# The tree layer's masks come out of Silu, and its output products change their shape

## The chip, the cores and the metric

One core of one Trainium2 chip runs the whole kernel in one launch. The metric is the device time of one execution in microseconds. Five engines take part, each with a queue that it works off strictly in order: TensorE (PE; PEld is its weight load), VectorE (DVE), ScalarE (ACT), GpSimd (POOL) and SyncE (SP, which here only issues DMAs). They wait for each other through semaphores.

## What the kernel computes

Eight batches of 512 tokens with 256 features pass two layers, each of the form `x + s * g` on a normalised x:

- Layer 0: s is attention with 16 heads, g the Silu of a mixture of 64 experts.
- Layer 1: s is a selective scan (512 inner channels, 16 states each), g the Silu of a tree layer.

The tree layer is what the change touches. Eight trees of depth 7 have 127 inner nodes and 128 leaves each:

```python
logits = x @ W_in.T + b_in                      # per tree 255 nodes
decisions = (logits > 0)
acts = silu(logits)
current = 0                                     # walk down, 7 levels
for d in range(7):
    moves = decisions[current]
    current = (current - (2**d - 1)) * 2 + moves + 2**(d+1) - 1
    dmap += one_hot(current)                    # the 8 nodes on the token's path
out = (acts * dmap) @ W_out.T
```

So only the 8 nodes on each token's path keep their activation.

## The kernel before

**One order for all engines.** `in_order(E)` (L148 to L493) writes the work down once; run with each engine's object in the place of E, it gives that engine's instructions in the same order. After layer 0's routing and experts come the 8 batches of the scan, 64 steps each. A step issues `ssm_step` (DVE: the scan L1551 and, where DVE does it, the product with C at L1556), then filler work, `ssm_mid` (ACT: the exponential for the next scan step, "decay", L1159, into one of two PSUM banks in turn), then filler again. The filler `filling()` is a generator: attention of batch b, the trees of batch b-1, attention of b+1 and so on. Each `yield` names the units that the piece before it is worth; a step takes 3.65 units (`FILL_PER_STEP`), less what the scan's side work (input projections, convolution, gates, output) is worth, and 1.8 (`FILL_PER_LAST`) once all attention is done. So in the steady part one tree phase lies between two attentions, and in the last stage the trees of batches 6 and 7 lie among scan steps alone.

**A tree phase (`trees(b)`, L188).** PE turns x (L1705), ACT copies it to SBUF (`xT1`, L1071). Then for r = 0 to 9 come `tree_a(r)` and `tree_b(r)`:

- `tree_a`: PE forms the logits of tree r, the leaves into bank 1, the inner nodes into bank 0 (L1930; each half is two fp32 products of 512 columns, and each fp32 product shows as two records). It then forms the path product of the inner nodes of tree r-1 into bank 2 (L1940): a bf16 matrix with +1 where the path to a node goes right at an ancestor and -1 where it goes left, times the 0/1 decisions. DVE makes the leaves' mask of tree r-2.
- `tree_b`: ACT takes the Silu of the leaves' logits, then of the inner nodes' (L1083, into `act_sb`); the second also waits for the decisions. DVE makes the decisions of tree r (L1493) and the inner nodes' mask of tree r-1 (L1505: 1 where the path product reaches the node's number of right turns, times the Silu). PE forms the output product of tree r-2 (L1959): four products of 512 columns that accumulate feature-major into banks 3 and 4, one per 128 features. It then forms the path product of the leaves of tree r-1.

At the end ACT copies the feature-major output (L1089), PE turns the x of attention b+2 into banks 2 and 3 (`att_begin`, L1736), turns the output back by token with eight transposes into banks 0 and 1 (L1971), and ACT takes its Silu as the gate g (L1095). The v products of attention b+2 follow (L1744).

**Weights** arrive by SP in rings of four trees; `tree_a` and `tree_b` issue the later ones, the out weights at `tree_b(r)` for tree r+1.

**ACT's tables.** Silu and Exp lie in different sets: ACT shows a table load before the first of either kind that follows the other, two per tree.

Of the kernel before, what the change touches and what calls it, by code (L numbers as in the profile page):

```python
# [55 lines left out]
BIG = 3.0e38  # L56
GONE = 65536.0
# [14 lines left out]
class Parts:  # L72
# [33 lines left out]
    def tree_a(self, b, r): pass  # L106
    def tree_b(self, b, r): pass
    def tree_o(self, b): pass
# [39 lines left out]
def in_order(E):  # L148
# [39 lines left out]
    def trees(b):  # L188
# [307 lines left out]
def build_program(nc, X, Wq, Wk, Wv, Wpost, gateT, gate_bias, w_gate, w_up, w_down, ln_gb, WinT, WxT, WdtT,  # L496
                  WoutT, chan, A_log, alpha, ffn_WinT, ffn_b, ffn_WoutT, path, need, tri, glt, slot_base, table_const, out):
# [25 lines left out]
    need_sb = sb("need_sb", [P, 2])  # L523
# [85 lines left out]
    act_sb = AT[:, 4:8, :]  # L609
# [3 lines left out]
    oT = AT[:, KC:2 * KC, :]  # L613
# [26 lines left out]
    W_FIRST, W_SMALL, W_ATT, W_SSM = 16 * 5, 16 * 8, 16 * 7, 16 * 4  # L640
# [9 lines left out]
    def stats_ssm(b):  # L650
# [25 lines left out]
    (tree_tr, tree_xT, tree_logit, tree_act, tree_dec, tree_path, tree_mask, tree_proj, tree_oT, tree_turn, tree_g1) = (sem("tree_" + n) for n in (  # L676
        "tr", "xT", "logit", "act", "dec", "path", "mask", "proj", "oT", "turn", "g1"))
# [70 lines left out]

    def att_place(n):

        return n // PAIR_STEPS, n % PAIR_STEPS // 2, n % 2
# [4 lines left out]
    def _(sp):  # L756
# [5 lines left out]
        class Sync(Parts):  # L762
            def loads(self):
# [10 lines left out]
                for dst, src in ((stage[:, 0:P], tri), (stage[:, P:3 * P], path), (need_sb[:, :], need), (ffn_b_sb[:, :], ffn_b),  # L774
# [131 lines left out]
    def _(act):  # L906
# [7 lines left out]
        class Scalar(Parts):  # L914
# [66 lines left out]
            def att_begin(self, b):  # L981
                for c in range(KC):
# [4 lines left out]
                    act.copy(xaT[:, c, :], bank[2 + c][:, :]).then_inc(att_xT, 1)  # L987
# [78 lines left out]
            def tree_begin(self, b):  # L1066
                for c in range(KC):
                    w.wait_ge(tree_tr, 2 * b + c + 1)
                    w.wait_ge(att_postmm, TILES * attended(b))
                    w.wait_ge(tree_turn, 2 * b)  # L1070
                    act.copy(xT1[:, c, :], bank[c][:, :]).then_inc(tree_xT, 1)  # L1071

            def tree_b(self, b, r):

                if r >= TREES:
                    return
                for half, m in ((1, P), (0, INNER)):
                    k = 2 * (r % 2) + half
                    w.wait_ge(tree_logit, 2 * (b * TREES + r) + 2 - half)
                    if half == 0:  # L1080
                        w.wait_ge(tree_dec, b * TREES + r + 1)
                    w.wait_ge(tree_mask, 2 * (b * TREES + r - 2) + half + 1 if r >= 2 else 2 * b * TREES)
                    act.activation(act_sb[0:m, k, :], bank[half][0:m, :], ACT.Silu,  # L1083
                                   bias=ffn_b_sb[0:m, 2 * r + half:2 * r + half + 1]).then_inc(tree_act, 1)

            def tree_o(self, b):
                w.wait_ge(tree_proj, 2 * TREES * (b + 1))
                for c in range(KC):
                    act.copy(oT[:, c, :], bank[3 + c][:, :]).then_inc(tree_oT, 1)  # L1089

            def tree_g(self, b):
                for j in range(2):
                    w.wait_ge(tree_turn, 2 * b + j + 1)
                    w.wait_ge(ssm_fin, 3 * TILES * b)
                    act.activation(g1[:, 2 * j:2 * j + 2, :].rearrange("p a b -> p (a b)"), bank[j][:, :], ACT.Silu).then_inc(tree_g1, 1)  # L1095
# [87 lines left out]
    def _(dve):  # L1183
# [38 lines left out]
        class Vector(Parts):  # L1222
# [12 lines left out]
            def first_end(self):  # L1235
                w.wait_ge(w_small, W_SMALL)
                dve.tensor_copy(tri_sb[:, :], stage[:, 0:P]).then_inc(dve_tri, 1)
                dve.tensor_copy(path_sb[0:INNER, :], stage[0:INNER, P:3 * P]).then_inc(dve_path, 1)
# [8 lines left out]
            def att_step(self, b, n):  # L1247
# [12 lines left out]
                if at == LAG_AV:  # L1260
# [3 lines left out]
                    if b >= 2:  # L1264
                        w.wait_ge(tree_turn, 2 * (b - 1))
# [831 lines left out]
```

## Time and profile before

| | us |
|---|---|
| median of 3 runs | 2780.19 (2778.13 to 2783.05) |
| span of the profiled execution, first to last instruction | 2757.0 |
| mean granted clock of TensorE | 0.937 of full |
| tree phases of batches 0 to 5, start to end | 727-833, 1035-1115, 1313-1393, 1600-1673, 1883-1949, 2164-2234 |
| tree phases of batches 6 and 7 (last stage) | 2443-2558, 2561-2686 |

The profiled execution has its span alone; no time of its own beside it is given, and the median of the runs lies 23.2 us above the span. "Busy" is the share of time in which an engine executes. Matmul records are pipelined, so that one that is listed with 0.6 us follows the next at shorter distance. A wait belongs to the instruction that waited and names what it waited for.

### The profile page before, as it was taken

The page shows a single profiled execution, that of the slowest core. Times are in us where ns is not written, and L with a number is a line of the kernel's source. Part 1 is how long each engine was busy: PE and PEld are TensorE (multiplying, and loading weights), DVE is VectorE, ACT ScalarE, POOL GpSimd, SP SyncE. Part 2 cuts the span into 40 slices and gives each one's busy share as a digit, 9 for nine tenths or more (in the row PEclk, how much of TensorE's full clock was granted, in tenths as well). Part 3 has the DMA queues.
Part 4 walks back from the last instruction along what each step waited for, and adds up shares of the span by engine and source line. Part 5 has one row for each costly group of instructions (what it writes and reads, how often), then busy time and mean ns, then how long its engine had stood idle before and what let it go on. Part 6 is the DMA issues. An engine that isn't in the chain of part 4 may idle for free.

```text
span 2757.0 us, 37611 instructions
## 1 busy us (share of the span) xinstructions
PE 2292.6 (83%) x12740; PEld 1332.1 (48%) x12744; DVE 1964.3 (71%) x2958; ACT 1810.2 (66%) x3324; POOL 1738.5 (63%) x1416
## 2 busy tenths in 40 slices
PE   5776889999588989898988898989898889977771
PEld 4444567775334554455444454445444544543331
DVE  5779855543347886787678766876777678879898
ACT  3556834446267876787677866786678578855752
POOL 1000064516747997788688868886987598755565
PEclk9898999999799999999999999999999999988895
DMA  5000178865535676565655565447544754476776
GB/s 155 24 20 5 38 205 241 244 204 87 94 89 116 135 153 143 113 121 124 141 113 107 113 158 110 99 102 178 103 99 87 167 114 99 99 168 139 177 164 148
DMA packets 282048, 344.44 MB, mean 125 GB/s; under 512 B 66175, under 2 KB 211534, under 8 KB 281856
## 3 DMA queue, kind: packets, MB, share of 16 engines
q0 software_dynamic: 84080, 175.67, 34.7%
q1 hardware_dynamic: 175264, 144.80, 18.1%
q10 hardware_dynamic: 22512, 21.57, 2.3%
q8 instruction: 102, 1.67, 0.3%
q14 instruction: 90, 0.74, 0.1%
HBM read 198.23 MB, written 26.80 MB: 82 GB/s over the span
## 4 chain that ended last, share of the span: by engine, by line
PE 28%; ACT 12%; issue 11%; DVE 11%; POOL 11%; DMA 1%; POOLq 0%; DVEq 0%; ACTq 0%
POOL arena L1676 5%; PE bank L1930 5%; DVE bank L1551 4%; PE bank L1959 4%; PE bank L1802 3%; PE bank L1795 3%; PE bank L1751 3%; PE bank L1852 2%; ACT Pr L1034 2%; POOL acc_sb L1654 2%; PE bank L1814 2%; POOL arena L1682 2%; ACT bank L1159 2%; ACT PT L1016 2%; POOL arena L1692 2%
## 5 line engine op out<-in xcount | busy, mean ns | idle before, releaser
L1676 POOL TENSOR_TENSOR arena<-arena 128x512 f32<-128x512 f32 x512 | 873.6, 1783 | 31.0 <-DVE arena L1542 31.0
L1654 POOL DMA_INDIRECT acc_sb<-ybuf,slot_idx x256 | 422.4, 1650 | 142.5 <-DMA ybuf<-arena 61.0
L1251 DVE TENSOR_REDUCE negmax<-bank 128x1 f32<-128x512 f32 x512 | 341.2, 679 | 239.6 <-PE bank L1795 239.1
L1159 ACT ACTIVATE bank<-arena,A_sb 128x512 f32<-128x512 f32 x512 | 354.4, 695 | 192.5 <-DVE arena L1556 166.2
L1682 POOL TENSOR_TENSOR arena<-arena 128x512 f32<-128x512 f32 x192 | 296.7, 1545 | 247.1 <-DVE arena L1551 246.7
L1034 ACT ACTIVATE Pr<-bank,negmax 128x512 f32<-128x512 f32 x512 | 359.2, 702 | 124.8 <-DVE negmax L1251 124.1
L1551 DVE TENSOR_TENSOR_SCAN bank<-bank,arena 128x512 f32<-128x512 f32 x320 | 390.4, 1220 | 31.6 <-ACT bank L1159 22.2
L1802 PE MATMUL bank<-ident,Pr 128*128 128x128 f32 x2048 | 343.8, 292 | 81.4 <-ACT PT L1016 80.5
L1802 PEld LDWEIGHTS bank<-ident,Pr 128*128 128x128 f32 x2048 | 230.6, 145 | 322.3 <-ACT PT L1016 189.1
L1016 ACT COPY PT<-bank 128x512 f32<-128x512 f32 x512 | 303.7, 593 | 122.5 <-PE bank L1802 106.6
L1795 PE MATMUL bank<-Kp,Qp 64*128 64x512 f32 x1024 | 308.7, 681 | 77.4 <-ACT Pr L1034 61.6
L1692 POOL DMA_DIRECT2D arena<-arena x255 | 282.6, 1108 | 127.1 <-DVE arena L1556 126.7
L1814 PE MATMUL bank<-PT,V_sb 128*64 128x128 f32 x4096 | 288.6, 284 | 4.5 <-ACT PT L1016 4.1
L1814 PEld LDWEIGHTS bank<-PT,V_sb 128*64 128x64 f32 x4096 | 225.4, 140 | 99.0 <-issue 92.5
L1551 DVE TENSOR_TENSOR_SCAN arena<-bank,arena 128x512 f32<-128x512 f32 x192 | 232.4, 1210 | 23.3 <-ACT bank L1159 17.7
L1556 DVE TENSOR_TENSOR arena<-bank,arena 128x512 f32<-128x512 f32 x320 | 221.1, 691 | 11.0
L1645 POOL DMA_INDIRECT arena<-rows,arena x128 | 129.2, 1009 | 104.9 <-DVE arena L1443 47.7
L1795 PEld LDWEIGHTS bank<-Kp,Qp 64*128 64x128 f32 x1024 | 81.5, 194 | 134.4 <-ACT Pr L1034 98.5
L1852 PE MATMUL bank<-Wpost_sb,AT 128*128 128x256 f32 x512 | 121.5, 398 | 22.9 <-DVE AT L1266 20.8
L1904 PE MATMUL bank<-arena 128*128 128x256 f32 x512 | 125.6, 389 | 10.7 <-DVE arena L1465 10.7
L1751 PE MATMUL bank<-xaT,Wq_sb 128*128 128x512 f32 x256 | 127.9, 623 | 3.4 <-ACT Pr L1034 3.0
L1630 POOL MEMSET arena<- 128x3840 f32 x1 | 3.3, 3300 | 192.0 <-PE bank L1878 192.0
(218 smaller groups left out, 3910.2 us busy)
## 6 DMA issues: line engine op xcount, KB each, us to landing
arena<-arena POOLq DMA_DIRECT2D x255, 512.0 KB, 5.3
arena<-bc_dram SPq DMA_DIRECT2D x256, 256.0 KB, 3.8
ybuf<-arena ACTq DMA_DIRECT2D x64, 256.0 KB, 4.3
arena<-in_w_gate SPq DMA_DIRECT2D x64, 128.0 KB, 3.2
arena<-in_w_up SPq DMA_DIRECT2D x64, 128.0 KB, 4.0
arena<-in_w_down SPq DMA_DIRECT2D x64, 128.0 KB, 4.7
arena<-in_X SPq DMA_DIRECT2D x8, 512.0 KB, 8.7
s_sb<-in_X SPq DMA_DIRECT2D x8, 512.0 KB, 6.2
```

Source lines behind the costliest of these rows:

```text
L1016: act.copy(PT[:, m % RING_P, :, :].rearrange("p a b -> p (a b)"), bank[PROBT][:, :]).then_inc(att_pt, 1)
L1034: act.activation(Pr[:, m % RING_P, :], bank[m % RING_S_ATT][:, :], ACT.Exp, bias=negmax[:, m % RING_STAT:m % RING_STAT + 1], accum_out=row ...
L1159: act.activation(bank[DECAY[g % 2]][:, :], dt_sb[:, size_slot(b, cb), :], ACT.Exp, scale=A_sb[:, cb, n:n + 1]).then_inc(ssm_decay, 1)
L1251: dve.tensor_reduce(negmax[:, m % RING_STAT:m % RING_STAT + 1], bank[m % RING_S_ATT][:, :], AX.X, ALU.max, negate=True).then_inc(att_max, 1)
L1551: dve.tensor_tensor_scan(v if c_by_pool(m) else decay, decay, v, 0.0, ALU.mult, ALU.add).then_inc(ssm_scan, 1)
L1654: pool.indirect_dma_start(acc_sb[:, i, :], None, ybuf, bass.IndirectOffsetOnAxis(ap=slot_idx[:, b * TILES + i, k:k + 1], axis=0), bounds_c ...
L1676: pool.tensor_tensor(st_sb[:, g % RING_S, :], u_sb[:, size_slot(b, cb), :], B_sb[:, load % RING_BC, :], ALU.mult).then_inc(ssm_input, 1)
L1682: pool.tensor_tensor(v, v, C_sb[:, load % RING_BC, :], ALU.mult).then_inc(ssm_c_pool, 1)
L1692: pool.dma_start(whole(xy[:, b % 2, cb - PAIR_CB + 1:cb + 1, :]), whole(st_sb[:, first:first + PAIR_CB, :]), accum_op=ALU.add).then_inc(ss ...
L1795: pe.matmul(bank[m % RING_S_ATT][:, :], Qp[own, p % 2, i * P:(i + 1) * P], Kp[own, p // 2 % 2, :], start=True, stop=True).then_inc(att_sco ...
L1802: ins = pe.transpose(bank[PROBT][:, c * P:(c + 1) * P], Pr[:, m % RING_P, c * P:(c + 1) * P], ident[:, :])
L1814: ins = pe.matmul(bank[AV][j * HD:(j + 1) * HD, i * P:(i + 1) * P], V_sb[:, c, g * HD:(g + 1) * HD], PT[:, (m + j) % RING_P, c, :], start= ...
```

## The change

- The path matrix holds +2^100 and -2^100 instead of 1 and -1, and a 128th row takes 2^100 off for each right turn. That row is multiplied by 1: the inner half's bias has a very large number in row 127, so that the decision there is always 1. For a node on the path the column's sum is 0, for any other it is a negative multiple of 2^100.
- The path product is accumulated onto the logits in their PSUM bank. The Silu of that sum plus bias is the masked activation, and ACT writes it directly into `masked`. The masks on DVE, `need_sb` with its load and `act_sb` go.
- Logits rotate over three banks. Per tree the order is `tree_inner(r)` (inner logits), `tree_out(r)` (decisions of r; output product of r-1), `tree_leaves(r)` (leaf logits, both path products of r, both Silus of r).
- The output product takes the masked values as weights and the out weights as the moving side: eight products of 256 columns, by token, into banks 3 and 4. The copies L1089 and the transposes L1971 go, and the gate's Silu reads banks 3 and 4.
- `att_begin` turns into banks 0 and 1 and no longer waits for the copies. The v products wait for `att_s` and, in bank 3, for the gate's first Silu.

```diff
@@ in_order, trees(b)
-        for r in range(TREES + 2):
+        for r in range(TREES):
             if 0 <= r - READY_AT < 2 and b + 2 < NB:
                 E.att_ready(b + 2, r - READY_AT)
-            E.tree_a(b, r)
-            yield 3.0 if r < TREES else 0.4
-            E.tree_b(b, r)
-            yield 3.0 if r >= 2 else 0.4
+            E.tree_inner(b, r)
+            yield 1.6
+            E.tree_out(b, r)
+            yield 2.8 if r else 0.4
+            E.tree_leaves(b, r)
+            yield 1.8
+        E.tree_out(b, TREES)
+        yield 2.8
...
-        E.tree_o(b)
@@ banks of the logits
+    def logit_bank(r, half):
+        return bank[(2 * r + half) % RING_LOGIT]
@@ SP
-            def tree_a(self, b, r):
+            def tree_inner(self, b, r):
                 if r >= 1 and r + RING_W - 1 < TREES:
                     self.tree_w(b, "in", r + RING_W - 1)
-            def tree_b(self, b, r):
+            def tree_out(self, b, r):
                 if 2 <= r + 1 < TREES:
                     self.tree_w(b, "out", r + 1)
@@ ACT
-            def tree_b(self, b, r):
...
+            def tree_leaves(self, b, r):
+                for half, m in enumerate((INNER, P)):
                     k = 2 * (r % 2) + half
...
+                    w.wait_ge(tree_path, 2 * (b * TREES + r) + half + 1)
+                    w.wait_ge(tree_proj, 2 * (b * TREES + r - 2) + half + 1 if r >= 2 else 2 * b * TREES)
...
+                    act.activation(masked[k][0:m, :], logit_bank(r, half)[0:m, :], ACT.Silu,
                                    bias=ffn_b_sb[0:m, 2 * r + half:2 * r + half + 1]).then_inc(tree_act, 1)
-            def tree_o(self, b):
...
-                    act.activation(g1[:, 2 * j:2 * j + 2, :].rearrange("p a b -> p (a b)"), bank[j][:, :], ACT.Silu).then_inc(tree_g1, 1)
+                    act.activation(g1[:, 2 * j:2 * j + 2, :].rearrange("p a b -> p (a b)"), bank[3 + j][:, :], ACT.Silu).then_inc(tree_g1, 1)
@@ DVE
-            def tree_a(self, b, r):
-                if r >= 2:
-                    self.mask(b, r - 2, 1)
-
-            def tree_b(self, b, r):
+            def tree_out(self, b, r):
                 if r < TREES:
-                    w.wait_ge(tree_logit, 2 * (b * TREES + r) + 2)
+                    w.wait_ge(tree_logit, 2 * (b * TREES + r) + 1)
...
-                    dve.tensor_scalar(dec_sb[0:INNER, r % 2, :], bank[0][0:INNER, :], ffn_b_sb[0:INNER, 2 * r:2 * r + 1], 0.0,
+                    dve.tensor_scalar(dec_sb[:, r % 2, :], logit_bank(r, 0)[:, :], ffn_b_sb[:, 2 * r:2 * r + 1], 0.0,
                                       ALU.add, ALU.is_gt).then_inc(tree_dec, 1)
-                if 1 <= r <= TREES:
-                    self.mask(b, r - 1, 0)
@@ PE
             def att_begin(self, b):
...
-                        ins = pe.transpose(bank[2 + c][:, i * P:(i + 1) * P], s_sb[:, b % 2, i, c * P:(c + 1) * P], ident[:, :])
+                        ins = pe.transpose(bank[c][:, i * P:(i + 1) * P], s_sb[:, b % 2, i, c * P:(c + 1) * P], ident[:, :])
             def att_v(self, b, i):
                 bk = 2 + i // 2
                 w.wait_ge(att_xT, 2 * (b + 1))
+                w.wait_ge(att_s, TILES * b)
+                if b >= 2 and i // 2:
+                    w.wait_ge(tree_g1, 2 * (b - 2) + 1)
             def logits(self, b, r, half):
...
+                w.wait_ge(tree_act, 2 * b * TREES + max(2 * r + half - RING_LOGIT + 1, 0))
+                for c in range(KC):
+                    ins = pe.matmul(logit_bank(r, half)[:, :], tree_in[r % RING_W][half][:, c, :], xT1[:, c, :], start=(c == 0), stop=False,
+                                    skip_group_check=True)
+                ins.then_inc(tree_logit, 1)
             def path(self, b, r, half):
                 w.wait_ge(tree_dec, b * TREES + r + 1)
...
+                pe.matmul(logit_bank(r, half)[:, :], path_sb[:, half * P:(half + 1) * P], dec_sb[:, r % 2, :], start=False, stop=True,
+                          skip_group_check=True).then_inc(tree_path, 1)
+            def tree_inner(self, b, r):
+                self.logits(b, r, 0)
+            def tree_leaves(self, b, r):
+                self.logits(b, r, 1)
+                for half in range(2):
+                    self.path(b, r, half)
+            def tree_out(self, b, r):
+                q = r - 1
...
+                for half, m in enumerate((INNER, P)):
+                    k = 2 * (q % 2) + half
+                    w.wait_ge(tree_act, 2 * (b * TREES + q) + half + 1)
+                    for i in range(TILES):
+                        ins = pe.matmul(bank[3 + i // 2][:, i % 2 * DM:(i % 2 + 1) * DM], masked[k][0:m, i * P:(i + 1) * P], tree_out[q % RING_W][half][0:m, :],
+                                        start=(q == 0 and half == 0 and i % 2 == 0), stop=(q == TREES - 1 and half == 1), skip_group_check=True)
+                    ins.then_inc(tree_proj, 1)
-            def tree_g(self, b):
...
@@ host_layout
-            path[up, col] = 1.0 if v == 2 * up + 2 else -1.0
-            need[col % P, col // P] += v == 2 * up + 2
+            path[up, col] = OFF_PATH if v == 2 * up + 2 else -OFF_PATH
+            path[INNER, col] -= OFF_PATH * (v == 2 * up + 2)
...
+        ffn_b[INNER, 2 * r] = BIG
```

## Rows read from the trace of the kernel before

**Rows 1.** Busy us, share of the span, instructions of each engine: the page, part 1.
```profile
...
PE 2292.6 (83%) x12740; PEld 1332.1 (48%) x12744; DVE 1964.3 (71%) x2958; ACT 1810.2 (66%) x3324; POOL 1738.5 (63%) x1416
...
```

**Rows 2.** Stages: window, length, busy us (instructions) per engine, clock, DMA share, GB/s.
```profile
...
1883.00:1949.00 66.00, 62.59 (x171) 28.48 (x169) 47.83 (x70) 48.89 (x62) 41.61 (x36) 1.00 0.69 160
...
2443.00:2570.00 127.00, 91.40 (x212) 39.00 (x210) 109.40 (x142) 81.86 (x110) 69.43 (x63) 0.86 0.69 155
...
```

**Rows 3.** Waits of PE, 1000 to 2260 us: total us, times, longest.
```profile
...
PE bank L1795 <- ACT Pr L1034: 30.8, 19, 7.7
...
PE bank L1940 <- DVE Pr L1505: 12.7, 11, 2.2
...
PE bank L1930 <- ACT AT L1083: 6.7, 4, 2.8
PE bank L1930 <- ACT AT L1071: 4.5, 5, 1.6
...
PE bank L1736 <- ACT AT L1089: 1.2, 5, 0.2
...
```

**Rows 4.** Waits of PE in batch 0's tree phase, 720 to 850 us.
```profile
...
PE bank L1940 <- DVE Pr L1505: 7.1, 3, 4.5
...
```

**Rows 5.** Timeline of PE: start, duration us, instruction, records, idle time before it.
```profile
...
1872.76 3.62 PE L2027 MATMUL bank<-WoutT_sb,arena 128*128 128x256 f32 x16
1876.22 3.62 PE L1852 MATMUL bank<-Wpost_sb,AT 128*128 128x256 f32 x16
...
1912.64 3.60 PE L1959 MATMUL bank<-Pr,V_sb 127*128 127x512 f32 x8
1916.08 0.38 PE L1940 MATMUL bank<-PT,path_sb 127*128 127x512 bf16 x1
1916.30 3.60 PE L1930 MATMUL bank<-AT,Qp 128*128 128x512 f32 x8
...
1947.97 1.09 PE L1971 MATMUL bank<-ident,AT 128*128 128x128 f32 x8
1948.95 3.72 PE L1744 MATMUL bank<-Wv_sb,xaT 128*128 128x256 f32 x16
...
```

**Rows 6.** Source view of L2027, 1840 to 1895 us: durations in ns.
```profile
...
L2027 PEld LDWEIGHTS bank<-WoutT_sb,arena x32: 190/190/190, 1872.5 to 1882.7; 128*128 128x128 f32 x32
...
```

**Rows 7.** Timeline of ACT, last stage: a break between two decays.
```profile
...
2487.42 1.28 ACT L1083 ACT_TABLE_LOAD   x1
2488.72 1.27 ACT L1083 ACTIVATE AT<-bank,ffn_b_sb 128x512 f32<-128x512 f32 x2
2490.00 1.28 ACT L1159 ACT_TABLE_LOAD   x1
2491.30 1.30 ACT L1159 ACTIVATE bank<-arena,A_sb 128x512 f32<-128x512 f32 x2
...
```

**Rows 8.** Timeline of DVE during the same break.
```profile
...
2487.76 0.74 DVE L1493 TENSOR_SCALAR PT<-bank,ffn_b_sb 127x512 bf16<-127x512 f32 x1
2488.42 0.74 DVE L1505 SCALAR_TENSOR_TENSOR Pr<-bank,need_sb,AT 127x512 f32<-127x512 f32 x1
2489.08 1.22 DVE L1551 TENSOR_TENSOR_SCAN bank<-bank,arena 128x512 f32<-128x512 f32 x1
2490.33 0.69 DVE L1556 TENSOR_TENSOR arena<-bank,arena 128x512 f32<-128x512 f32 x1
2492.02 1.23 DVE L1551 TENSOR_TENSOR_SCAN bank<-bank,arena 128x512 f32<-128x512 f32 x1 [1.00 <-ACT bank L1159]
...
```

**Rows 9.** Waits of DVE, last stage, 2443 to 2686 us.
```profile
...
DVE bank L1551 <- ACT bank L1159: 6.1, 8, 2.0
...
DVE Pr L1505 <- PE bank L1940: 2.4, 4, 0.8
...
DVE PT L1505 <- PE bank L1940: 1.3, 2, 0.9
...
```

**Rows 10.** Waits of PE, last stage, 2443 to 2686 us.
```profile
...
PE bank L1995 <- DVE arena L1517: 5.0, 2, 3.3
...
```

More of the change, by code:

```diff
@@ L56 @@
 BIG = 3.0e38
+OFF_PATH = 2.0 ** 100
+RING_LOGIT = 3
 GONE = 65536.0
@@ L675, in build_program @@
     tree_in_w, tree_out_w = sems("tree_in_w", RING_W), sems("tree_out_w", RING_W)
-    (tree_tr, tree_xT, tree_logit, tree_act, tree_dec, tree_path, tree_mask, tree_proj, tree_oT, tree_turn, tree_g1) = (sem("tree_" + n) for n in (
-        "tr", "xT", "logit", "act", "dec", "path", "mask", "proj", "oT", "turn", "g1"))
+    (tree_tr, tree_xT, tree_logit, tree_act, tree_dec, tree_path, tree_proj, tree_g1) = (sem("tree_" + n) for n in (
+        "tr", "xT", "logit", "act", "dec", "path", "proj", "g1"))
     b_in, c_in, bc_out, alpha_ok = sems("b_in", RING_BC), sems("c_in", RING_BC), sem("bc_out"), sem("alpha_ok")
@@ L773, in loads @@
                 load_x(3)
-                for dst, src in ((stage[:, 0:P], tri), (stage[:, P:3 * P], path), (need_sb[:, :], need), (ffn_b_sb[:, :], ffn_b),
+                for dst, src in ((stage[:, 0:P], tri), (stage[:, P:3 * P], path), (ffn_b_sb[:, :], ffn_b),
                                  (ln_gb_sb[:, :, :], ln_gb), (chan_sb[:, :, :], chan), (A_sb[:, :, :], A_log), (alpha_sb[:, :], broadcast(alpha, 1))):
@@ L986, in att_begin @@
                         w.wait_ge(tree_proj, 2 * TREES * (b - 1))
-                    act.copy(xaT[:, c, :], bank[2 + c][:, :]).then_inc(att_xT, 1)
+                    act.copy(xaT[:, c, :], bank[c][:, :]).then_inc(att_xT, 1)
             def att_v(self, b, i):
@@ L1928, in logits @@
-                w.wait_ge(tree_act, 2 * (b * TREES + r) - half)
+                w.wait_ge(att_s, TILES * attended(b))
+                w.wait_ge(tree_act, 2 * b * TREES + max(2 * r + half - RING_LOGIT + 1, 0))
                 for c in range(KC):
-                    ins = pe.matmul(bank[half][0:m, :], tree_in[r % RING_W][half][:, c, 0:m], xT1[:, c, :], start=(c == 0), stop=(c == KC - 1))
+                    ins = pe.matmul(logit_bank(r, half)[:, :], tree_in[r % RING_W][half][:, c, :], xT1[:, c, :], start=(c == 0), stop=False,
+                                    skip_group_check=True)
@@ L1931, in logits @@
                 ins.then_inc(tree_logit, 1)
             def path(self, b, r, half):
-                m = (INNER, P)[half]
                 w.wait_ge(tree_dec, b * TREES + r + 1)
-                w.wait_ge(tree_xT, 2 * (b + 1))
-                w.wait_ge(tree_mask, 2 * (b * TREES + r) + half)
                 w.wait_ge(dve_path, 1)
-                w.wait_ge(att_s, TILES * attended(b))
-                pe.matmul(bank[2][0:m, :], path_sb[0:INNER, half * P:half * P + m], dec_sb[0:INNER, r % 2, :], start=True, stop=True).then_inc(tree_path, 1)
@@ L1942, in tree_a @@
-            def tree_a(self, b, r):
-                if r < TREES:
-                    for half in (1, 0):
-                        self.logits(b, r, half)
-                if 1 <= r <= TREES:
-                    self.path(b, r - 1, 0)
-            def tree_b(self, b, r):
-                q = r - 2
-                if q >= 0:
-                    w.wait_ge(tree_out_w[q % RING_W], 32 * ((b * TREES + q) // RING_W + 1))
-                    w.wait_ge(att_at, HEADS // 2 * attended(b))
-                    w.wait_ge(att_s, TILES * attended(b))
-                    for half, m in enumerate((INNER, P)):
-                        k = 2 * (q % 2) + half
-                        w.wait_ge(tree_mask, 2 * (b * TREES + q) + half + 1)
-                        for c in range(KC):
-                            ins = pe.matmul(bank[3 + c][:, :], tree_out[q % RING_W][half][0:m, c * P:(c + 1) * P], masked[k][0:m, :],
-                                            start=(q == 0 and half == 0), stop=(q == TREES - 1 and half == 1))
-                        ins.then_inc(tree_proj, 1)
-                if 1 <= r <= TREES:
-                    self.path(b, r - 1, 1)
```

78 lines of the change are left out of this document (22 added, 56 removed).

## The prediction

> **What bounds the kernel now.** I read the page's busy times first [rows 1]: PE is busy 83% of 2757.0 us, no other engine over 71%. The table of stages [rows 2] splits that. In a tree phase of the steady part (1883 to 1949 us, batch 4) PE is busy 62.59 of 66 us at full granted clock: the phase is a queue of matmuls with 3.4 us of holes. In the last stage, with no attention left, PE falls to 91.40 of 127 us (2443 to 2570) while DVE has 109.40: there the scan on DVE sets the end, and the trees of batches 6 and 7 ride along. So the change has two prices, one on PE for the phases of batches 0 to 5 and one on DVE for those of batches 6 and 7. PE's waits say which holes the trees make [rows 3, 4]; the timelines give each step's length in line [rows 5 to 8]; the waits of the last stage say what ends DVE's idle time there [rows 9, 10].
>
> **PE, batches 1 to 5.** Between 1000 and 2260 us lie five tree phases. The waits of tree products in them [rows 3] are L1940 for a mask 12.7, L1930 for a Silu 6.7, L1930 for the x copy L1071 4.5, L1736 for the copies of the feature-major output 1.2: 25.1 us. Behind each phase stand the eight transposes of L1971, started at 1947.97 with the next product at 1948.95 [rows 5]: 0.98 us, 4.9 in five phases. That is 30.0 in all. The x copy stays.
>
> The output products become eight of 256 columns instead of four of 512. Four of 512 take 1912.64 to 1916.08, 3.44 us. Eight fp32 products of 256 columns with their own weight loads are there already, L2027: 1872.76 to 1876.22, 3.46 us [rows 5]. So the swap costs 0.02 per tree, and I put it at nothing; cover gone, it would be the extra weight loads (a rival below). The path product keeps its 0.22 (1916.08 to 1916.30), with 128 instead of 127 rows. The decision with one row more, the bias table and the dropped small load at the start cost nothing on any path: the instruction counts do not change, and the load stands among the first weights.
>
> The Trainium skill (Perfetto Trace Analysis, section "Identifying the Most-Contended Engine") speaks against the swap: matmul busy time misjudges TensorE, and the busy share of weight loads is one of the measures to go by, which the change raises from the 48% of [rows 1]. The trace agrees about the 83% (in-line times are below the durations), but L2027, with a load of 0.190 before each of its products [rows 6], shows loads at that density hidden.
>
> What PE waits for afterwards, none of it in this trace, so estimates from near rows:
> - The first decision of a phase: only logits(0,1), 1.72 us (half of 3.44), lies between logits(0,0) and the path product. The decision takes 0.66 [rows 8], but can stand behind a scan of 1.22. Between 0 and 2, I take 1 per phase: 5.
> - The end of a phase: product 7 follows path(7) at once and waits for a Silu of 0.64 [rows 7] and the hand-over: 0.75. The v products wait for a copy of Silu's size, no longer covered by the transposes: 0.9. Their second half waits for the gate's Silu from bank 3: 0.4. Bounds 1 to 4; I take 2.05 per phase: 10.
> - In the middle, a product waiting for Silu(r-1) when ACT stands in a decay: bounds 0 and 48 (the slower rival); I take 3.
>
> The x copy's 4.5 is outside this account on both sides. Net: 30.0 - 4.5 - 18 = 7.5 us. Not all of it reaches the end: right behind the phase the first scores wait for the softmax, with 30.8 us on L1795 for L1034 in these phases [rows 3], a chain over DVE and ACT that starts when the scan steps let it. I let it take a third: 5 us remain. Bounds: -5 (loss) to 24.
>
> **Batch 0.** L1940 waits 7.1 us for masks there [rows 4]. Other waits (the scan's input chain) lie in the same stretch, so I keep 3 of it (0 to 8).
>
> **DVE, last stage.** One mask takes 0.66 us in line (2488.42 to 2489.08 [rows 8]); two per tree, 16 trees: 32 x 0.66 = 21.1 us less. But DVE is not simply busy. ACT leaves the decays for the Silus with two table loads: from the load at 2487.42 to the end of the decay at 2491.30 + 0.65 it is 4.53 us [rows 7]. Decays are two ahead, so DVE has two scan steps of 1.22 + 0.69 = 1.9 us and whatever else is queued. In this break it had a decision and a mask beside them (2487.76 and 2488.42), and still idled 1.00 at 2492.02 [rows 8]; over the stage this idle time is 6.1 us [rows 9]. Take the mask out of the break and the break does not get shorter: DVE idles 0.66 more. Of a tree's two masks one falls in the break and one outside it, so I count half: 16 x 0.66 = 10.5 us gained, with bounds of 0 (both masks were cover) and 21.1 (neither). The waits of masks for path products, 2.4 + 1.3 = 3.7 us [rows 9], go. New is that a Silu waits for the path product: whatever holds PE is handed to ACT and so to the decays. PE is held by the scan's own products, L1995 5.0 us [rows 10]; I charge 3 (0 to 8). Sum: 10.5 + 3.7 - 3 = 11.2 us. The stretch behind 2686 us is scan alone and stays.
>
> The Trainium skill (ScalarE: Activation LUTs, section "What ACT_TABLE_LOAD costs") gives 1283 ns for a load and about 1380 ns of drain beside it. The load's time agrees with the 1.28 here; the drain does not appear, since the Silu starts at 2488.72, 1.30 after the load, and the next load right at the Silus' end [rows 7]. With two uncovered drains of 1.38 in 16 breaks the last stage would come out 44 us longer than I sum it, 2805 in all; the rows exclude it, and I give it no chance.
>
> **Queues that the moves pass.** On SP the out weights are issued at the same call but used one tree earlier: two trees, about 15 us, of lead instead of three; no PE wait of the trees names these loads, and I charge nothing (if a load came late, it would be PE's next hole). POOL gets nothing new. ACT's Silus now come as a pair behind the path products, with the second kind of decay queued behind them: that is the last stage's charge above. DVE's decision waits for one logits product instead of two, so DVE is held for 1.72 us less per tree, off the path in the steady part. The v products' wait for the gate's Silu holds the whole of PE's queue, which the 0.4 prices.
>
> **The sum.** 5 + 3 + 11.2 = 19.2 us off the span of 2757.0: 2737.8. The three runs have a median of 2780.19, 23.2 above that span; I carry these 23.2 along: 2761.
>
> **Rivals.**
> - All of it counts: masks were no cover (21.1 + 3.7), the middle waits and the break add nothing, batch 0 gives 7, the steady phases 13. 45 us: 2735. For it: DVE is the busiest engine of the last stage in [rows 2]. Against it: the idle time of [rows 9] exists with the masks in place.
> - Nothing is left: the break swallows both masks, the softmax chain behind each phase swallows the phases' gain, 3 us remain: 2777. For it: 4.53 against two steps of 1.9, and L1795's 30.8. Against: some trees have their masks outside the break, and batch 0's wait is long.
> - Slower: the new order is only one tree deep. Product r-1 waits for Silu(r-1), which now waits for path(r-1); before, products ran two trees behind. Cover is path 0.22 + logits 1.72 = 1.94 us; a Silu that starts at once is done after about 1.1. So it decides when ACT comes to the Silu more than about 0.85 us late, as it does if one table load of 1.28 isn't run ahead of the wait, or if a decay that waits for DVE stands before it. At 1 us per tree, 48 trees in batches 0 to 5 cost 48, less 23 of gains: +25, 2805. Against: ACT's work per tree (2 loads 2.57, 2 Silus 1.27, decays 1.2) is 5.0 of PE's 7.6, and the load at 2487.42 starts without waiting for the Silu's data.
> - The eight extra weight loads of a tree (four more fp32 products, two passes) are not hidden. At 0.19 each [rows 6] they cost 1.5 per tree, 73 over 48 trees, less the gains: 2834. For it: PE's load path is busy 48% already. Against it: L2027's pace in [rows 5].
>
> **How the numbers follow.** Forecast 0.50, all 0.17, nothing 0.18, one-deep 0.13, bare weight loads 0.02. About 0.2%, 5.6 us, is what a measurement of this kernel can tell from no change: faster is below 2774.6, which holds the first two, 0.67; the third is the same, 0.18; slower 0.15. The likeliest case alone spans 2751 to 2771. With the ends of the unknown costs, 2742 to 2786 leaves out a third of "all" and most of "one-deep", under 0.2.
>
> **What would show it.** In the profile after: no rows for masks, feature-major copies or turn transposes; output products in groups of sixteen records every 3.46 us; DVE's idle time before scans for ACT in the last stage grown from 6 to about 17 us, and the stretch from the start of batch 6's trees to the end shorter by some 11 from 314; a wait of about 0.75 on PE before product 7 of each phase, and hardly any before products 0 to 6. Wrong would be: waits of output products for Silu in every tree; output products at over 3.6 us; DVE idle in the last stage grown by 20 or not at all; or phases that end earlier with a first score that starts no earlier.

## The result and the profile after

The changed kernel takes 2735.71 us (median of 4 runs, 2729.36 to 2737.45) against 2779.16 for the kernel before (4 runs, 2767.21 to 2783.05): ratio 0.9851, 95% interval 0.983 to 0.9872, by that ratio some 41 us faster (the medians are 43.5 apart). In a second measurement it was 2725.8 against 2773.7, ratio 0.9838 (0.982 to 0.9856), 45 us by the ratio. The direction was forecast, the size was not: 19 us were forecast, and the time lies below the range.

The page of the changed kernel, part 1 (columns as in [rows 1]): DVE has 80 us less, PE 12 us less, weight loads 92 us more.

```profile
PE 2280.7 (83%) x13155; PEld 1424.3 (52%) x13192; DVE 1884.1 (69%) x2830; ACT 1796.4 (66%) x3310; POOL 1738.2 (64%) x1416
```

The stages (columns as in [rows 2]): batch 4's tree phase, and the beginning of the last stage. PE is busy 65.96 of 70 us in the first; weight loads went from 28.48 to 42.98.

```profile
1871.00:1941.00 70.00, 65.96 (x236) 42.98 (x239) 41.15 (x62) 51.45 (x65) 48.52 (x43) 0.98 0.69 155
2430.00:2557.00 127.00, 90.60 (x258) 50.57 (x260) 104.37 (x131) 84.44 (x114) 73.24 (x67) 0.84 0.71 162
```

PE's waits from 1010 to 2240 us, the same five tree phases as [rows 3]. L1774 are scores, L1938 output products, L1727 v products, L1907 logits. Where the rows of [rows 3] that the trees make had 25.1 us, the last five rows here have 13.5: 3.3 for the Silus, 3.2 and 3.0 for the x copies of attention and trees, 1.5 for the gate, and 2.5, once, for `s_sb`, the attention's result, for which logits now wait. The scores' wait for the softmax fell from 30.8 to 21.8. Other waits of the attentions grew, though: PE's idle time in them, all waits together, went only from 132.9 to 131.2 us (second traces of both kernels, five stretches from the first v product to the next x copy of the trees).

```profile
PE bank L1774 <- ACT Pr L1040: 21.8, 18, 5.1
PE bank L1774 <- ACT Qp L1008: 7.7, 3, 4.7
...
PE bank L1938 <- ACT Pr L1086: 3.3, 5, 0.7
PE bank L1727 <- ACT xaT L993: 3.2, 5, 0.7
PE bank L1907 <- ACT AT L1076: 3.0, 3, 1.6
...
PE bank L1907 <- DVE s_sb L1266: 2.5, 1, 2.5
...
PE bank L1727 <- ACT g L1093: 1.5, 3, 0.5
```

PE at the end of batch 4's phase. Output products come in sixteen records per 3.46 us (1925.47 to 1928.93), as L2027 in [rows 5] had it; no product waits for a Silu but the last one (0.65), and the v products wait 0.73 for the x copy.

```profile
1925.47 3.62 PE L1938 MATMUL bank<-V_sb,Pr 127*128 127x256 f32 x16
1928.93 1.88 PE L1907 MATMUL bank<-AT,xaT 128*128 128x512 f32 x4
1930.64 0.59 PE L1914 MATMUL bank<-PT,path_sb 128*128 128x512 bf16 x2
1931.89 1.97 PE L1938 MATMUL bank<-xaT,Pr 127*128 127x256 f32 x8 [0.65 <-ACT Pr L1086]
...
1937.19 3.90 PE L1727 MATMUL bank<-Wv_sb,xaT 128*128 128x256 f32 x16 [0.73 <-ACT xaT L993]
```

DVE's waits in the last stage, 2430 to 2669 us, as [rows 9]: the waits of masks are gone, the wait of scans for ACT grew from 6.1 to 26.4 us (22.6 in the second trace).

```profile
DVE bank L1531 <- ACT bank L1157: 26.4, 14, 5.5
DVE arena L1516 <- ACT arena L1135: 2.8, 2, 2.3
```

### The profile page after: what moved, and what is told of

Read it like the earlier page. It is cut to its first block, busy times and chain, and to the rows that moved or that the text cites. A ratio compares the mean times of both kernels' runs of the same rounds, so it can differ in the third digit from the quotient of the medians.

```text
span 2732.1 us, 38184 instructions
## 1 busy us (share of the span) xinstructions
PE 2280.7 (83%) x13155; PEld 1424.3 (52%) x13192; DVE 1884.1 (69%) x2830; ACT 1796.4 (66%) x3310; POOL 1738.2 (64%) x1416
## 4 chain that ended last, share of the span: by engine, by line
PE 24%; POOL 18%; issue 12%; DVE 9%; ACT 9%; DMA 1%; POOLq 0%; another core or an unknown queue 0%; DVEq 0%; SPq 0%; ACTq 0%
POOL arena L1656 7%; POOL acc_sb L1634 5%; PE bank L1938 4%; PE bank L1907 4%; DVE bank L1531 3%; POOL arena L1662 3%; POOL arena L1672 3%; PE bank L1831 2%; PE bank L1774 2%; PE bank L1781 2%; PE bank L1793 2%; PE bank L1734 2%; ACT Pr L1040 2%; ACT bank L1157 1%; PE bank L1985 1%
## 5 line engine op out<-in xcount | busy, mean ns | idle before, releaser
L1774 PE MATMUL bank<-Kp,Qp 64*128 64x512 f32 x1024 | 305.4, 674 | 70.2 <-ACT Pr L1040 59.5
L1774 PEld LDWEIGHTS bank<-Kp,Qp 64*128 64x128 f32 x1024 | 80.3, 191 | 126.3 <-ACT Pr L1040 87.5
L1485 DVE TENSOR_SCALAR PT<-bank,ffn_b_sb 128x512 bf16<-128x512 f32 x64 | 47.8, 747 | 113.7 <-PE bank L1907 113.7
```

What stands on the lines that cost most here:

```text
L1774: pe.matmul(bank[m % RING_S_ATT][:, :], Qp[own, p % 2, i * P:(i + 1) * P], Kp[own, p // 2 % 2, :], start=True, stop=True).then_inc(att_sco ...
```

## The experiments

All times are set against runs of the kernel before on the same chip. The table gives the stretches of each trace: from the start to the first x copy of tree phase 0, from there to that of phase 1, on to that of phase 6, and to the end; and the span.

| kernel | ahead of the trees | batch 0 | batches 1 to 5 | last stage | span |
|---|---|---|---|---|---|
| before | 725.6 | 308.9 | 1409.8 | 312.8 | 2757.0 |
| before_again | 742.3 | 306.8 | 1406.8 | 312.8 | 2768.7 |
| changed | 742.1 | 299.8 | 1388.2 | 302.0 | 2732.1 |
| after_again | 738.4 | 298.1 | 1386.5 | 297.2 | 2720.2 |
| masks_only | 746.5 | 295.6 | 1388.1 | 302.0 | 2732.2 |
| token_only | 742.0 | 309.2 | 1403.7 | 312.3 | 2767.2 |
| nomask_old_order | 740.4 | 315.2 | 1454.7 | 309.1 | 2819.4 |
| nomask_three_deep | 743.4 | 305.8 | 1393.7 | 289.5 | 2732.5 |
| pad_pe | 743.4 | 305.0 | 1411.9 | 302.1 | 2762.4 |
| dve_steady | 743.2 | 296.2 | 1394.9 | 302.1 | 2736.4 |
| dve_last | 743.0 | 302.0 | 1389.5 | 340.2 | 2774.7 |
| dve_last_masksize | 741.6 | 295.6 | 1387.1 | 313.0 | 2737.3 |
| tail_tuned | 747.3 | 300.0 | 1373.3 | 292.9 | 2713.5 |

**The two kernels once more.** A profiled execution's time lies some 2 us above its span (2734.21 and 2732.1 for the changed kernel, 2770.52 and 2768.7 for before_again), so all but some 2 of the 23.2 us between the first trace of before and its runs were time inside an execution.

> The kernel before, unchanged, for a second trace. Its profiled execution of the first time (span 2757.0) lay 10 to 26 us under its other runs. Theory A: what differs between executions is one event outside the changed code, a stop of PE of 10 us or more in the experts' stage between 340 and 400 us, which the first trace of before lacks and the trace of after has; then a slower execution of before has that stop too, its first scan step starts at 800 us or later instead of 789.6, and from there on it takes the same 1967 us. Theory B: executions differ by the granted clock along the way; then the first scan step starts within 5 us of 789.6 and the rest takes 1980 to 1990.

> The changed kernel, unchanged, for a second trace. From the first scan step to the end the first trace takes 1937 us, 30 less than before. Theory A: it is again within 5 us of that, and the median is 2734. Theory B: it moves by 10 us or more with the half-clock stretches.

Measured: 2775.07 us (ratio to before 1.0009) and 2725.8 (0.9838). Theory A for the first trace: the second trace of before has two stops of PE between 350 and 390 us that the first lacks (4.01 and 7.85), and with smaller ones reaches the trees 16.7 us later; behind that the two agree within 5 us. The timeline of PE in the second trace of before:

```profile
355.11 1.11 PE L1802 MATMUL bank<-ident,Pr 128*128 128x128 f32 x4 [4.01 <-ACT PT L1016]
...
385.43 1.09 PE L1891 MATMUL bank<-ident,arena 128*128 128x128 f32 x4 [7.85 <-DVE arena L1457]
```

All twelve other traces have a stop of 6.6 to 9.7 us between 384 and 390 us; the first trace of before has none over 2.5 us in this stretch. So that trace was of a short execution. From the first scan step on, the changed kernel took 1936.8 and 1930.4 us, 6.4 apart, a little more than theory A allowed, and the median is 8 us under the 2734 that A named; they differ in the last attention and the last stage, where the first has more time at half clock, a granted clock of 0.5 (27.3 against 13.7 us in tree phase 6). What DVE waits for in such a stop, the profile does not say.

**One part at a time.** `masks_only` keeps the feature-major output of before:

```diff
-                    for i in range(TILES):
-                        ins = pe.matmul(bank[3 + i // 2][...], masked[k][0:m, i * P:(i + 1) * P], tree_out[q % RING_W][half][0:m, :], ...)
+                    for c in range(KC):
+                        ins = pe.matmul(bank[3 + c][:, :], tree_out[q % RING_W][half][0:m, c * P:(c + 1) * P], masked[k][0:m, :], ...)
...
+            def tree_o(self, b):
...
+                    act.copy(oT[:, c, :], bank[3 + c][:, :]).then_inc(tree_oT, 1)
```

> The masks part alone: path products onto the logits, Silu gives the masked values, new order of a tree; but output products feature-major with four products of 512 columns, copies and turn back as before. Theory P1 (the masks carry nearly everything, the token-major output only its tail of 1 to 2 us per phase): 30 to 36 us under before, 2743 to 2749. Theory P2 (the missing tail lets the attention behind each phase start earlier and gives back several us more per batch): 10 to 20 under before, 2758 to 2768.

`token_only` is the reverse on the kernel before.

> The output part alone: masks on DVE and the two-deep order of before, but output products by token (eight of 256 columns), no copies, no turn, gate's Silu from banks 3 and 4. P1: 4 to 9 us under before (six tails of 1 to 1.5), 2770 to 2775. P2: 20 to 30 under before, 2750 to 2758. If eight products of 256 columns cost more than four of 512 in their place, it is slower than before: at 0.5 us per tree by 24.

Measured: masks_only 2734.09 us, ratio 0.9862 (0.9845 to 0.988), 40 under before; token_only 2771.69, ratio 0.9995 (0.9983 to 1.0006). P1 holds for the masks, a little better than it said; the output part alone gave less than P1 (2 us, within the interval of no change), though its batches 1 to 5 are 3.1 us shorter (the turn's 4.9 are gone, and PE's idle time in the five tree phases is 2.4 longer). Eight products of 256 columns cost nothing over four of 512.

**Is it DVE's time or PE's wait?** `dve_steady` puts idle DVE operations, two per tree, where the masks stood, in batches 0 to 5; `dve_last` the same in batches 6 and 7. The first of the two in dve_steady:

```diff
+                if 1 <= r <= TREES and b < 6:
...
+                    dve.scalar_tensor_tensor(AT[:, 4 + 0, :], AT[:, 6, :], ffn_b_sb[:, 1:2], AT[:, 7, :], ALU.is_ge, ALU.mult).then_inc(tree_dum, 1)
```

> The changed kernel with two idle DVE operations per tree (128x512 fp32, the masks' operation, SBUF to a scratch tile that nobody reads) in the places of the masks, in batches 0 to 5 only; no engine waits for them. 96 x about 0.66 = 63 us of DVE work come back, without the chain PE - DVE - PE. The changed kernel is at 0.984 of before (2726 against 2774). Theory S1 (in the steady part it was the wait of PE for a mask that cost, not DVE's time): 0 to 8 us over the changed kernel, ratio 0.984 to 0.987. Theory S2 (DVE's time itself costs, because its queue holds scan steps, decays and first scores): 15 to 30 us over, ratio 0.989 to 0.995.

> The same idle DVE operations in batches 6 and 7 only: 32 x 0.66 = 21.1 us of DVE work where the scan on DVE sets the end. Theory E1 (as predicted: half of them fill the break in which ACT loads its tables): 10.5 us over the changed kernel, ratio 0.988, and DVE's idle time before scans for ACT in the last stage goes down by 10. Theory E2 (they never were cover): 21 over, ratio 0.9915, idle time unchanged. Theory E0 (all cover): 0 to 3 over.

Measured: dve_steady 2738.17 us, ratio 0.9855 (0.9831 to 0.9878), 0.0017 or 5 us over the changed kernel, less than the intervals of the two ratios can tell apart: S1. This although the operations were longer than the masks and made 128 us together instead of 63 (source view, ns min/median/max, one of the two lines):

```profile
L1491 DVE SCALAR_TENSOR_TENSOR AT<-AT,ffn_b_sb x48: 625/1262/3625, 763.2 to 2207.2; 128x512 f32<-128x512 f32 x48
```

The 5 us follow the granted clock more than any wait of PE. In the trace, batches 1 to 5 are 6.7 us longer than in the first trace of the changed kernel, with 23.9 us more at half clock (105.8 against 81.9) and with less idle time of PE (142.2 against 144.0); the two of its five executions with a mean clock of 0.938 and 0.940 took 2728.9 and 2729.4 us, as the changed kernel does at that clock. What lowered the clock in the other three stays open.

dve_last took 2769.07, ratio 0.9971, 37 us over. That fits none of the theories; 61 us of work had gone in instead of 21. It was repeated with an operand in PSUM, as the masks had, between scan and product:

```diff
+                    if m in MORE:
...
+                        dve.scalar_tensor_tensor(AT[:, 4, :], bank[DECAY[m % 2]][:, :], ffn_b_sb[:, 1:2], AT[:, 7, :], ALU.is_ge, ALU.mult).then_inc(tree_dum, 1)
```

> The changed kernel with 32 idle DVE operations of the masks' kind and operands (PSUM and SBUF, about 0.74 us each, 21 in line) between scan and product of steps 408 to 485, where the trees of batches 6 and 7 run; nobody waits for them. dve_last put in 61 us, because its operation with two SBUF operands took up to 3.7 us. Theory E1 (about half of the masks were cover for the break in which ACT loads its tables): 8 to 12 us over the changed kernel, ratio 0.987 to 0.988, DVE's idle time before scans for ACT from 21 to 25 down by 8 to 13. Theory E2 (no cover): 19 to 22 over, ratio 0.991 to 0.992.

Measured: 2739.18 us, ratio 0.9882 (0.9863 to 0.9901), 12 us over the changed kernel; DVE's wait for ACT is 17.2, down from 26.4 and 22.6 in the two traces of the changed kernel. That is E1 at its upper edge, with a fall of that wait by 9.2 or 5.4, where E1 said 8 to 13. The intervals of the two ratios put the 12 us between 5 and 19, so by the times alone E2 is only just out. The traces say the same more sharply: from phase 6's x copy to the end DVE is busy for 273.7 us, against 253.5 in the first trace of the changed kernel; of these 20.2, 11.0 make the stretch longer (313.0 against 302.0, at much the same 120 and 117 us of half clock) and 9.2 go into DVE's idle time (39.3 against 48.5). Waits of DVE, 2422 to 2672 us:

```profile
DVE bank L1532 <- ACT bank L1158: 17.2, 10, 4.6
```

**How much of a tree phase reaches the end?**

```diff
+                    for n in range(4):
+                        pe.matmul(bank[n % 2][:, :], Wk_sb[:, 0, 0:P], Wq_sb[:, 0, 0:SEQ], start=True, stop=True)
                 for c in range(KC):
```

> The changed kernel with four more fp32 products of 512 columns (3.44 us in line, their result is overwritten by the x transposes that follow) at the end of the tree phases of batches 0 to 5: 20.6 us of PE. It asks how much of a tree phase's length reaches the end. As predicted (a third passes the attention's softmax chain): 7 us over the changed kernel, ratio 0.9865. Rival (all of it passes): 18 to 24 over, ratio 0.990 to 0.9925.

Measured: 2754.68 us, ratio 0.9919 (0.99 to 0.9937), 22 us over the changed kernel for 20.6 put in (15 to 30 by the intervals of the two ratios; 19 against the changed kernel's first measurement). The rival holds, a third does not. The trace (of an execution of 2764.65 us) has the five padded phases 17.2 us longer, just what was put in, and in the attentions behind them only 2.7 us less idle time of PE than the first trace of the changed kernel. Batches 1 to 5 are 23.7 us longer there and not 17.2, with 20.5 us more at half clock (102.4 against 81.9), so some of what passes may be the clock's. The timeline shows what was put in (1954.98 to 1958.41), with the same wait of 0.73 behind it:

```profile
1954.98 3.60 PE L1715 MATMUL bank<-Wq_sb,Wk_sb 128*128 128x512 f32 x8
1958.41 1.04 PE L1718 MATMUL bank<-ident,s_sb 128*128 128x128 f32 x8
1960.18 3.90 PE L1729 MATMUL bank<-Wv_sb,xaT 128*128 128x256 f32 x16 [0.73 <-ACT xaT L993]
```

**Masks gone, order kept.** The kernel before without its masks (nothing takes their place, so its output leaves the masking out), Silus writing straight into `masked`:

```diff
-                    w.wait_ge(tree_mask, 2 * (b * TREES + r - 2) + half + 1 if r >= 2 else 2 * b * TREES)
-                    act.activation(act_sb[0:m, k, :], bank[half][0:m, :], ACT.Silu,
+                    w.wait_ge(tree_proj, 2 * (b * TREES + r - 2) + half + 1 if r >= 2 else 2 * b * TREES)
...
+                    act.activation(masked[k][0:m, :], bank[half][0:m, :], ACT.Silu,
```

> The kernel before with the masking left out: Silu writes into the tiles that the output product reads, path products are made and nobody reads them, no masks on DVE; everything else, the order of a tree, the two-deep products, copies and turn, as before. Theory M1 (the gain is that masks and the waits for them go): as masks_only, 36 to 42 us under before, ratio 0.985 to 0.987. Theory M2 (the new order of a tree and the three rotating banks carry half): 15 to 25 under, ratio 0.991 to 0.9945.

Measured: 2821.22 us, ratio 1.017 (1.0151 to 1.0189): slower by 46, which neither theory had. Waits of PE, 1040 to 2302 us: the logits L1916 wait 50 us for Silus, which wait for the output product of two trees before, and that stands behind the logits in this order. `act_sb` had been a stage of buffers.

```profile
PE bank L1916 <- ACT PT L1085: 26.8, 13, 2.6
...
PE bank L1916 <- ACT Pr L1085: 23.2, 13, 2.8
```

With a ring of three trees for the Silus:

```diff
-    masked = [Pr[:, 0, :], Pr[:, 1, :], Pr[:, 2, :], PT[:, 0, :, :]...]
+    masked = [Pr[:, 0, :], Pr[:, 1, :], Pr[:, 2, :], PT[:, 0, :, :]..., AT[:, 4, :], AT[:, 5, :]]
...
-                    k = 2 * (r % 2) + half
+                    k = 2 * (r % 3) + half
...
-                    w.wait_ge(tree_mask, 2 * (b * TREES + r - 2) + half + 1 if r >= 2 else 2 * b * TREES)
...
+                    w.wait_ge(tree_proj, 2 * (b * TREES + r - 3) + half + 1 if r >= 3 else 2 * b * TREES)
```

> The kernel before with the masking left out, as nomask_old_order, but the Silus write into a ring of three trees instead of two, so that they no longer wait for the output product of the tree two before, which stands behind the next logits in the old order. Theory M1 (the loss of nomask_old_order came from that missing buffer, and masks and their waits are the gain): no PE wait of logits for Silus over 1 us per phase, 33 to 42 us under before, ratio 0.985 to 0.988. Theory M2 (the order of the old tree loses time by itself): ratio 0.99 or more, with PE waits of logits left in the tree phases.

Measured: 2735.31 us, ratio 0.9863 (0.9848 to 0.9878), 38 under before. M1 holds for the sum, not for its parts. In the old order the masks' going gives 23.3 us in the last stage, more than all their 21.1, and 13.1 in batches 1 to 5; in the new order (masks_only) 10.8 and 18.7, and 11.2 instead of 1.0 in batch 0. The granted clock differs too: in batch 0 the trace has 41.5 us at half clock against 25.5 in masks_only, in the last stage 97.5 against 117.1, so these parts are not the order's alone. The waits of logits for Silus did not vanish, as M1 wanted (9.7 us remain in the five phases). Waits of DVE in its last stage, 2441 to 2667 us, against 26.4 in the changed kernel:

```profile
DVE bank L1538 <- ACT bank L1162: 13.8, 10, 2.2
```

**A version past both kernels**, the changed kernel with what pad_pe taught (the main parts of its edit):

```diff
+        if b + 2 < NB:
+            E.att_begin(b + 2)
         E.tree_out(b, TREES)
-        yield 2.8
...
-    tree_home = [... for v in (Kp, Qp, V_sb..., xaT)]
+    tree_home = [... for v in (xaT, Kp, V_sb..., Qp)]
...
-        for i in range(TILES):
+        for i in range(2):
             E.att_v(b, i)
...
         for j in range(2):
             E.att_lead(b, j)
+        for i in range(2, TILES):
+            E.att_v(b, i)
```

> A version past the changed kernel, from pad_pe: PE time of the tree phases reaches the end in full, so the waits at their end should too. The x of the next attention is turned before the last output product, into banks 1 and 2 (the product covers the x copy, the turn covers the last Silu); key and query products stand between the first and the second pair of v products (they cover the gate's Silu, and the v products cover the query copy); the weight ring's homes are permuted so that x's tile is free early. Waits to go per batch: last product for Silu 0.7, v for x copy 0.7, v for gate 0.3, first score for query copy 1 to 4.7. If PE's time counts in full: 12 to 20 us under the changed kernel, ratio 0.977 to 0.9795. If the first score then waits for the softmax chain instead: 0 to 5 under.

Measured: 2703.73 us, ratio 0.9749 (0.9736 to 0.9762): 25 under the changed kernel, 69 under before; more than expected. The trace is of an execution of 2715.68 us, 12 above the median. In it batches 1 to 5 are 13 us shorter than in after_again, the last stage 4; from where the rest of the 25 comes it does not show. The timeline of PE at the end of batch 4's phase: x is turned right behind the last path products, and neither the last output product nor the v products wait. The first score still waits 1.69 for the query copy, and over the five batches the scores' wait for the softmax is 29.6 us (21.8 in the changed kernel), so not every wait that went was gained.

```profile
1926.42 0.59 PE L1919 MATMUL bank<-PT,path_sb 128*128 128x512 bf16 x2
1926.85 1.38 PE L1719 MATMUL bank<-ident,s_sb 128*128 128x128 f32 x8
1928.07 1.89 PE L1943 MATMUL bank<-Qp,Pr 127*128 127x256 f32 x8
1929.80 1.89 PE L1943 MATMUL bank<-Qp,PT 128*128 128x256 f32 x8
1931.53 1.89 PE L1730 MATMUL bank<-Wv_sb,xaT 128*128 128x256 f32 x8
...
1940.26 1.13 PE L1779 MATMUL bank<-Kp,Qp 64*128 64x512 f32 x4 [1.69 <-ACT Qp L1010]
```

## Why the prediction was wrong

The mechanism was the forecast one, and so were most prices of single steps. What failed is the sum for the tree phases: it counted waits that did not come (10 of 18 us), passed over a wait in batch 0 that went, and let only two thirds of a gain through that in sum came through whole. From before_again to the two traces of the changed kernel, which all have the stops ahead of the trees:

| term | predicted | after_again | first trace of the changed kernel |
|---|---|---|---|
| ahead of the trees | 0 | 742.3 to 738.4: -3.9 | 742.1: -0.2 |
| batch 0 | -3 | 306.8 to 298.1: -8.7 | 299.8: -7.0 |
| batches 1 to 5 | -5 | 1406.8 to 1386.5: -20.3 | 1388.2: -18.6 |
| last stage | -11.2 | 312.8 to 297.2: -15.6 | 302.0: -10.8 |
| sum | -19.2 | -48.5 | -36.6 |

The 41 and 45 us that the ratios give lie between the two sums.

- **"Net: 30.0 - 4.5 - 18 = 7.5 us."** Of the 18 us of new waits 8.0 came. The end of a phase was priced about right: the last product's Silu 0.65 (0.75 forecast), the v products' x copy 0.73 (0.9), the gate 1.5 in five phases (0.4 each), in sum 3.3 + 3.2 + 1.5 = 8.0 us where 10 were forecast. But the first decision of a phase, 1 us each in the sum, made no PE wait over 0.2, and the middle waits, 3 us, did not come at all. The trees' x copy took 3.0 us where it had taken 4.5, and the 2.5 us of logits for `s_sb` are new and were not forecast. The idle time of PE in the five phases fell from 25.8 to 15.3. The bounds put to this net, -5 and 24, do not follow from its terms either: with the least of each new wait (0, 1 per phase, 0) 20.5 us remain, and the lower one leaves out the 48 of the middle waits.
- **"I let it take a third: 5 us remain"** failed in sum, not in every attention. From the first x copy to the first v product the five phases went from 366.7 to 345.0 us, the attentions behind them from 1040.0 to 1041.5: they took about nothing of the phases' 21.7. pad_pe agrees: 20.6 us of PE put in behind the phases cost 22. But single attentions differ. Those behind phases 2 to 4 became 2.1, 2.6 and 6.7 us shorter, the one behind phase 1 became 3.9 longer, and the last one, of batch 7 behind phase 5, became 8.9 longer (210.2 to 219.1), more than the 6.4 us that phase 5 had gained. There the scores wait 9.5 us for the softmax, and the kernel before has no such row in that stretch, so the feared chain exists in that one place. PE's waits in the attention of batch 7, after_again, 2204 to 2423 us:

```profile
PE bank L1774 <- ACT Pr L1040: 9.5, 8, 2.7
```

- dve_steady's 5 us come with more time at half clock and less idle time of PE, so they are no sign that DVE's relief gained anything in these batches.
- So batches 1 to 5 are (sums over PE's records): idle time of PE 158.8 to 144.9, 13.9; turn 4.9; time at half clock 78.5 to 75.1 us, which at half speed is an estimated 1.7. Sum 20.5 of the 20.3 measured.
- **Batch 0, "I keep 3 of it".** PE's idle time fell from 45.0 to 36.5, by 8.5 of the 8.7 us. The other waits of that stretch, the scan's input chain, did not grow into the place of the mask waits, so the 7.1 could have been kept whole. And the prediction left out the row beside it, the logits' wait for a Silu; it went too, and 3.0 us of output products waiting for Silus came. The row left out (before, 720 to 850 us), and the new one (first trace of the changed kernel, 740 to 860 us):

```profile
PE bank L1930 <- ACT AT L1083: 4.1, 3, 1.5
...
PE bank L1938 <- ACT Pr L1086: 3.0, 2, 2.4
```

- **The last stage, 11.2,** lies between the two traces (10.8 and 15.6). From phase 6's x copy to the end DVE is busy for 21.3 us less (274.8 to 253.5 in the first trace of the changed kernel) and idle for 10.5 more (38.0 to 48.5; 43.8 in after_again): about the half that was counted. The single row went otherwise: the scans' wait for ACT was to grow from 6 to 17 and grew to 26.4 and 22.6, the first of them by the 20 that the prediction had named as a sign of being wrong. That the total came out is because smaller rows fell by about as much as it overshot, the masks' 3.7 among them. dve_last_masksize bears out that about half of such work counts in the changed kernel. But that holds for the new order only. In the old order (nomask_three_deep) the stage loses 23.3 us and DVE's idle time does not grow (38.0 to 36.7), although its wait for ACT does, from 6.1 to 13.8: there nearly all of the masks' 21.1 + 3.7 counts. Against that the changed kernel's stage is 12.5 us longer in its first trace and 7.7 in the second, where I had charged 3 for the new order. Silus wait for a path product once in each trace, 3.9 and 3.1 us, which is near that charge; the rest stays open. The clock may be part of it (97.5 us at half clock in that stage, against 117.1 and 100.3 in the changed kernel).
- **The swap of the output products** at 3.46 us against 3.44 was right to the hundredth, with PE's weight-load share up from 48% to 52%. The rule weighed there from the Trainium skill (Perfetto Trace Analysis, "Identifying the Most-Contended Engine") names that share as a measure; here it rose and nothing was lost (masks_only, which has neither the swap nor what it saves, the turn and the copies, is 8 us slower than the changed kernel, with intervals that overlap).
- **The rivals.** "All of it" (2735) hit the time by parts that cancel: it had 13 us for the phases of batches 1 to 5 (measured 20.3 and 18.6) and 24.8 for the last stage (15.6 and 10.8), where the break did take its share. The stated range begins at 2742, above that rival's own time, so it left out more of it than the third it names. "One-deep" did not happen in the steady part: no product but each phase's last waits for its Silu in batches 1 to 5 of the changed kernel.
- **The 23.2 us carried along** were right to carry: the runs have the stops that the first trace lacks. The trace alone would have shown 24.9 us of gain, since the first trace of the changed kernel has the stop.

Open: why the scores of batch 7's attention wait for the softmax in the changed kernel and not in the kernel before. In tail_tuned that row is 1.4 us, and this attention takes 209.5.

## What to carry to other kernels

Where PE was the busiest engine in phase after phase, PE time that went in one phase was in sum not lost in the next (21.7 us in the phases, 20.3 at the end): a waiting row in the next phase is no sure sink, and a few products put in test it cheaply. When a buffer goes with the operation that it served, count the trees in flight again: the same masks removed in the old order cost 46 us with two buffers and gained 38 with three. And compare a landmark ahead of the changed code in both traces before their spans are compared.

## What the runs showed of the hardware

A DVE operation with two operands in SBUF (scalar_tensor_tensor, 128x512 fp32) took 0.62 to 3.6 us in batches 0 to 5 (dve_steady), 0.74 to 3.7 (one 4.9) in the last stage (dve_last); with one operand in PSUM all 32 took 0.750 to 0.752, 21 of them beside a POOL `tensor_tensor`. All 26 of the first kind that had no POOL instruction beside them took at most 0.746 us; all 49 that took over 1.5 us lay beside a POOL `tensor_tensor`, though some beside one stayed short:

```profile
L1490 DVE SCALAR_TENSOR_TENSOR AT<-AT,ffn_b_sb x16: 741/1809/3686, 2450.7 to 2701.4; 128x512 f32<-128x512 f32 x16
```

```profile
L1540 DVE SCALAR_TENSOR_TENSOR AT<-bank,ffn_b_sb,AT x32: 750/751/752, 2430.6 to 2667.2; 128x512 f32<-128x512 f32 x32
```

The Trainium skill (GPSIMD Engine Reference, section "1. Specifications") says that the SBUF interfaces are shared with VectorE, with contention for DVE instructions that have two SBUF inputs; these two rows agree.
